# Transposing the down weights just ahead of the output product, and cutting the last absolute h into five pieces

## The chip, the cores and the metric

The kernel runs on one core of a Trainium2 chip. The metric is the device time of one execution in microseconds (us); of several executions the median counts.

## The reference, cut to what matters

An adaptive layer norm (a small two-layer adapter chosen by profile, then a normalisation with gain and bias) makes c for 8 tiles of 512 tokens by 256. A gated feed-forward with simulated quantisation follows, and its result is added to x:

```
x    = act_qdq(c)                                  # 16 bits, one scale for the whole tensor
up   = act_qdq(x @ lpbq_dequant(w_up).T)           # u
gate = act_qdq(x @ lpbq_dequant(w_gate).T)
sig  = fixed_qdq_u16(sigmoid(gate))
gate = act_qdq(gate * sig)                         # h
o    = act_qdq(gate * up)                          # the product of h and u
out  = x_in + o @ lpbq_dequant(w_down).T
act_qdq(x): scale = max(|x|) / 32767; round(x / scale) * scale
lpbq_dequant(w): the same with 4 bits, per block of 32 in a row
```

Each `act_qdq` needs the largest absolute value over all 8 tiles before its first rounded value exists. The hidden width is 768. So the work falls into stages with a global maximum between them.

## The kernel before, in words

T = 8 tiles, P = 128 partitions. A tile of c is 128 x 1024 (TE), a tile of gate, h or u is 128 x 3072 (TI), half a tile 128 x 1536 (HALF). All engines run programs written out by hand; the order within an engine is the order of the code, and engines meet at semaphores (`wait_ge`).

- **Front** (0 to 60 us): the adapter, the norm and its maximum. TensorE also transposes the gate weights.
- **Gate** (60 to 139 us): pairs of tiles p = 0 to 3 by a seven-product (Strassen-like) scheme, steps P2, P1, P6, P5, P3, P7, P4 in `gate_product` (L1397). ScalarE copies products out of PSUM (`copy_products`, L687), VectorE adds and takes maxima (L954 to L976). The up and down weights, which GpSimd quantises here (`quantise_weight`, L467 to L473), are transposed by TensorE in between (`turn_weight`, L1311), by the list `turns` (L311): after P1 of pair 2 eight blocks of 128 x 128 of the up weights; after P1 of pair 3 the last four of the up weights and four of the down weights; after P5 of pair 3 the last eight of the down weights. ScalarE copies them out (`copy_weights`, L668). The gate's maximum ends the stage (L819).
- **Up** (139 to 220 us): the product u (L1343), beside the sigmoid and h. Its maximum ends the stage.
- **Product maximum** (220 to 252 us): the largest |h * u|. Sixteen half tiles n = 0 to 15. For each, ScalarE writes |u| into one of two PSUM buffers `ua` (L766), and VectorE multiplies it with |h| and keeps the maximum (L1092). VectorE's n waits for ScalarE's n (`uabs_ok`); ScalarE's n waits for VectorE's n - 2 (`omax_ok`, as there are two buffers). |h| of tiles 0 to 6 is ready; that of tile 7 is made by ScalarE between its |u|, in pieces (L771), after the n that `LAST_HABS_AFTER` lists; VectorE makes its last quarter ahead of the loop (L1077). GpSimd rounds u (L584) and then forms four sums of the down weights (L596 to L601), needed by the fast products. TensorE has nothing to do but small products on the identity matrix that serve to bring its clock up (`keep_clock`, L1224), paced by `WARM_PACED`; then it spreads the maximum over the partitions (`spread_max`, L1331).
- **Output** (254 us to the end): VectorE rounds h * u (L1105, L1126), ScalarE widens it (L779, L794), TensorE multiplies by the down weights: tiles 0 and 1 plainly (`project_out`, L1441), then three pairs by the seven-product scheme (`multiply`, L1468), for which VectorE forms sums (L1140) and adds products to the output (L1145, L1163).

TensorE begins the fast products only when all four weight sums are there, `pe.wait_ge(wsum_ok, 4)`.

```
            for products, n in WARM_PACED:
                pe.wait_ge(omax_ok, products)
                keep_clock(n)
            spread_max()
            keep_clock(WARM[4])
```

Of the kernel before, what the change touches and what calls it, by code (L numbers as in the profile page):

```python
# [5 lines left out]
P = 128  # L6
# [8 lines left out]
BLOCK = 32  # L15
# [9 lines left out]
def adaln_ffn_kernel(nc, x, x_turned, profile, down_w, down_b, up_w, up_b, ln_g, ln_b, w_gate, w_up, w_down, out):  # L25
# [23 lines left out]
    LAST_HABS_AFTER = (1, 8, 10)  # L49
# [6 lines left out]
    WARM_PACED = ((2 * T - 5, 8), (2 * T - 3, 8), (2 * T - 2, 7), (2 * T - 1, 7))  # L56
# [27 lines left out]
    with ExitStack() as ctx:  # L84
# [210 lines left out]
        spilled = sem("spilled")  # L295
        late_hq_ok = sem("late_hq_ok")
# [14 lines left out]
        turns = [[(1, wuT, 0, 8, 6)], [(1, wuT, 8, 12, 6), (2, wdT, 0, 4, 7)], [(2, wdT, 4, 12, 6)]]  # L311
        NTURN = len(turns)
# [130 lines left out]
        def _(pool):  # L443
# [18 lines left out]
            def quantise_weight(m):  # L462

                pool.wait_ge(wscale_ok, m + 1)
                wide, fine = (v.rearrange("p (n b) -> p n b", b=BLOCK) for v in (wnat[m], wdeq[m]))
                s, inv = (wscale[:, m, k, :].rearrange("p (n a) -> p n a", a=1).to_broadcast([P, NB, BLOCK]) for k in (0, 1))
                pool.tensor_tensor(fine, wide, inv, ALU.mult).then_inc(wint_ok, 1)  # L467
                pool.wait_ge(wint_ok, 3 * m - 2)
                pool.tensor_scalar(wdeq[m], wdeq[m], 1.0, INT_ROUND, ALU.mult, ALU.add).then_inc(wint_ok, 1)
                pool.wait_ge(wint_ok, 3 * m - 1)  # L470
                pool.tensor_scalar(wdeq[m], wdeq[m], -INT_ROUND, 1.0, ALU.add, ALU.mult).then_inc(wint_ok, 1)
                pool.wait_ge(wint_ok, 3 * m)
                pool.tensor_tensor(fine, fine, s, ALU.mult).then_inc(wdeq_ok, 1)  # L473
# [121 lines left out]
            pool.wait_ge(wT_sb, sum(len(turn) for turn in turns))  # L595
# [8 lines left out]
        def _(act):  # L604
# [84 lines left out]
            for p in GPAIRS:  # L689
                for step in GCOPIES:  # L690
                    copy_products(p, step)
                    if p >= 2 and step == "P1":
                        copy_weights(p - 2)
                    if p == T // 2 - 1 and step == "P5":
                        copy_weights(NTURN - 1)
# [64 lines left out]
            for n in range(2 * T):  # L760
# [6 lines left out]
                if n in LAST_HABS_AFTER:  # L767
                    lo = TI // 4 * LAST_HABS_AFTER.index(n)
                    act.wait_ge(hq_ok, T - 1)
                    act.wait_ge(habs_ok, len(ABS_ORDER))  # L770
                    act.activation(habs(T - 1)[:, lo:lo + TI // 4], gtile(T - 1)[:, lo:lo + TI // 4], ACT.Abs, scale=col(K_H))\  # L771
                        .then_inc(habs_ok, 1)

            def widen(t, s, cuts=CUTS):
                for n in range(cuts):
                    lo, hi = cut_of(n, cuts)
                    act.wait_ge(oq16_ok, rounded(t, n) - (0 if cuts == CUTS else FIRST_CUTS - CUTS))
                    act.activation(oq32[s][:, lo:hi], turn16[s][:, lo:hi], ACT.Copy).then_inc(oq32_ok, 1)  # L779

# [21 lines left out]
        def _(dve):  # L802
# [271 lines left out]
            lo = TI // 4 * len(LAST_HABS_AFTER)  # L1074
# [4 lines left out]
            for n in range(2 * T):  # L1079
# [6 lines left out]
                if t == T - 1:  # L1086
                    dve.wait_ge(habs_ok, len(ABS_ORDER) + n % 2 + 2)
                    dve.wait_ge(habs2_ok, len(HABS_AFTER_UMAX) + 1)
# [131 lines left out]
        def _(pe):  # L1220
# [80 lines left out]
            def turn_weight(m, lo, hi, bank):  # L1301

                pe.wait_ge(wdeq_ok, m + 1)
                for n in range(lo, hi):
# [3 lines left out]
                    else:  # L1308
                        j, c = n // HC, n % HC
                        src = wdeq[m][:, I * c + P * j:I * c + P * (j + 1)]  # L1310
# [88 lines left out]
            for p in GPAIRS:  # L1399
                for step in GSTEPS:  # L1400
# [3 lines left out]
                    if p == T // 2 - 1 and step == "P5":  # L1404
                        turn_some(NTURN - 1)
# [21 lines left out]
            for products, n in WARM_PACED:  # L1427
                pe.wait_ge(omax_ok, products)
                keep_clock(n)
            spread_max()  # L1430
# [14 lines left out]
            pe.wait_ge(pair_sb, 3 + (GPLAIN + T) * NPAIR)  # L1445
            project_out(0, 0, FIRST_CUTS)
# [60 lines left out]
```

## Time and profile before

| | |
|---|---|
| median of 3 runs | 334.23 us (334.22, 334.23, 335.87) |
| the profiled execution's own time | 336.38 us |
| its span in the trace | 333.4 us |
| TensorE busy | 296.0 us, 89% |
| VectorE busy | 281.8 us, 85% |
| ScalarE busy | 195.0 us, 59% |
| GpSimd busy | 160.7 us, 48% |

The profile is of one execution. Its span leaves out some 3 us around the instructions, so its own time is larger. PE is TensorE's products, PEld its loads of weights, DVE VectorE, ACT ScalarE, POOL GpSimd, SP the queue that issues transfers.
### The profile page before, as it was taken

The numbers are of one execution on the slowest core, as the hardware profiler recorded it, in microseconds if no ns is written. First come the engines' busy times: TensorE is split into PE (matmuls) and PEld (weight loads), VectorE is DVE, ScalarE is ACT, GpSimd is POOL, SyncE is SP. The second block draws the span as 40 slices with busy tenths as digits, with TensorE's granted clock in tenths as the row PEclk, the third lists the DMA queues.
The fourth block names the chain that finished last, engine by engine and source line by source line (L and its number), as shares of the span: only waits on it lengthen the run. The fifth ranks groups of instructions, "written<-read, shape, count | busy, mean of one in ns | idle before, by whom it ended". The sixth has DMA issues, their size and how long they took to land.

```text
span 333.4 us, 2935 instructions
## 1 busy us (share of the span) xinstructions
PE 296.0 (89%) x894; PEld 153.8 (46%) x894; DVE 281.8 (85%) x366; ACT 195.0 (59%) x211; POOL 160.7 (48%) x109
## 2 busy tenths in 40 slices
PE   7769998999999999999999999930089999999996
PEld 6446677544444454444444444410077444443443
DVE  2767898949997794988999989999999997999943
ACT  2156879444547455299999978898984710403100
POOL 0685778499999920132366019999784000000000
PEclk9989999999999999999999999995569999999999
DMA  8999800000000000012417000065643006133112
GB/s 259 341 383 384 306 1 3 0 0 0 0 2 1 0 0 0 0 70 121 189 71 307 0 0 1 0 236 213 257 178 126 0 30 223 43 129 112 71 56 94
DMA packets 14030, 35.05 MB, mean 105 GB/s; under 512 B 1320, under 2 KB 7232, under 8 KB 13248
## 3 DMA queue, kind: packets, MB, share of 16 engines
q1 hardware_dynamic: 13088, 33.58, 27.4%
q10 hardware_dynamic: 928, 1.31, 1.2%
q8 instruction: 6, 0.10, 0.1%
q14 instruction: 8, 0.07, 0.1%
HBM read 24.40 MB, written 10.49 MB: 105 GB/s over the span
## 4 chain that ended last, share of the span: by engine, by line
PE 66%; DVE 19%; issue 6%; ACT 4%; DMA 2%; SPq 1%; POOL 1%; DVEq 0%; ACTq 0%; POOLq 0%
PE ps L1343 22%; PE ps L1397 20%; PE ps L1468 9%; PE ps L1441 6%; PE ps L1245 3%; DVE mx L812 3%; PE ps L1235 3%; DVE gint L1092 2%; DVE wuT L1092 2%; ACT ps L766 2%; DMA gbuf<-in_L_cond_down_w 2%; DVE gbuf L1163 2%; DVE gbuf L1140 2%; PE ps L1256 1%; DVE wuT L1126 1%
## 5 line engine op out<-in xcount | busy, mean ns | idle before, releaser
L1343 PE MATMUL ps<-ubuf,wuT 128*128 (+1 forms) x192 | 83.0, 593 | 0.0
L1343 PEld LDWEIGHTS ps<-ubuf,wuT 128*128 128x128 f32 x192 | 36.2, 190 | 45.2 <-issue 44.3
L687 ACT ACTIVATE gbuf<-ps 128x512 f32<-128x512 f32 x48 | 28.7, 597 | 22.8 <-PE ps L1397 22.7
L1224 PE MATMUL ps<-ident 128*128 128x128 f32 x122 | 18.7, 318 | 24.8 <-DVE mx L1092 22.5
L1397 PE MATMUL ps<-ubuf,gbuf 128*128 128x512 f32 x90 | 39.7, 593 | 0.5 <-DVE ubuf L936 0.5
L812 DVE TENSOR_REDUCE mx<-ubuf 128x1 f32<-128x1024 f32 (+1 forms) x31 | 34.9, 1177 | 0.4 <-ACT ubuf L707 0.2
L571 POOL TENSOR_SCALAR gbuf<-gbuf,sc 128x3072 int16<-128x3072 f32 (+1 forms) x9 | 22.8, 2540 | 17.8 <-DVE sc L832 17.0
L1397 PE MATMUL ps<-gbuf 128*128 128x512 f32 x72 | 31.4, 592 | 0.0
L1224 PEld LDWEIGHTS ps<-ident 128*128 128x128 f32 x122 | 17.7, 229 | 26.0 <-DVE mx L1092 23.0
L812 DVE TENSOR_REDUCE mx<-gbuf 128x1 f32<-128x1536 f32 x16 | 27.7, 1750 | 0.4
L1397 PEld LDWEIGHTS ps<-ubuf,gbuf 128*128 128x128 f32 x90 | 16.9, 190 | 21.3 <-issue 20.4
L457 POOL TENSOR_TENSOR gbuf<-gbuf 128x1024 f32<-128x1024 f32 x8 | 20.2, 2521 | 9.8 <-DMA gbuf<-in_L_cond_up_b 9.7
L707 ACT ACTIVATE ubuf<-ps 128x1024 f32<-128x1024 f32 x24 | 23.2, 1012 | 2.7 <-PE ps L1343 2.7
L1163 DVE SCALAR_TENSOR_TENSOR gbuf<-ps,sc,gbuf 128x512 f32<-128x512 f32 (+1 forms) x23 | 16.4, 724 | 9.1 <-PE ps L1468 9.0
L1245 PE MATMUL ps<-gbuf 128*128 128x256 f32 x64 | 17.2, 416 | 4.9 <-issue 3.5
L1397 PEld LDWEIGHTS ps<-gbuf 128*128 128x128 f32 x72 | 13.6, 190 | 16.7 <-issue 16.5
L1441 PE MATMUL ps<-ubuf,wdT 128*128 128x512 f32 (+1 forms) x52 | 20.8, 561 | 0.4 <-ACT ubuf L779 0.4
L634 ACT ACTIVATE gbuf<-gbuf,ubuf 128x256 f32<-128x256 f32 x28 | 14.5, 590 | 8.4 <-POOL ubuf L490 8.4
L1468 PE MATMUL ps<-gbuf 128*128 128x512 f32 (+1 forms) x48 | 19.0, 542 | 0.3 <-DVE gbuf L1163 0.3
L545 POOL TENSOR_SCALAR gint<-gbuf,sc 128x1536 int16<-128x1536 f32 (+1 forms) x3 | 5.9, 1973 | 27.4 <-DVE sc L832 21.7
L766 ACT ACTIVATE ps<-ubuf,sc 128x1536 int32<-128x1536 f32 x12 | 18.2, 1536 | 1.4 <-DVE mx L1092 1.0
L584 POOL TENSOR_SCALAR ubuf<-ubuf,sc 128x3072 int16<-128x3072 f32 (+1 forms) x7 | 17.2, 2459 | 2.6 <-ACT ps L766 2.4
(155 smaller groups left out, 568.4 us busy)
## 6 DMA issues: line engine op xcount, KB each, us to landing
up_spill<-ubuf SPq DMA_DIRECT2D x4, 1536.0 KB, 5.1
gbuf<-in_x SPq DMA_DIRECT2D x8, 512.0 KB, 8.1
ubuf<-in_x_turned SPq DMA_DIRECT2D x7, 512.0 KB, 8.5
ubuf<-up_spill SPq DMA_DIRECT2D x2, 1536.0 KB, 8.1
gbuf<-up_spill SPq DMA_DIRECT2D x4, 768.0 KB, 5.1
out<-gbuf SPq DMA_DIRECT2D x11, 256.0 KB, 2.0
gbuf<-in_x_turned SPq DMA_DIRECT2D x4, 512.0 KB, 4.1
gbuf<-in_x_turned SPq DMA_DIRECT2D x8, 256.0 KB, 3.7
```

What stands on the lines that cost most here:

```text
L571: pool.tensor_scalar(h16[:, 2 * TI * t + lo:2 * TI * t + hi], gtile(t)[:, lo:hi], col(K_H), -1.0, ALU.mult, ALU.mult)\
L687: act.activation(to[:, S * unit:S * (unit + 1)], ps[:, bank + unit, :], ACT.Copy).then_inc(gcopy_sb, 1)
L707: act.activation(ubuf[:, o:o + 2 * S], ps[:, 2 * q:2 * q + 2, :], ACT.Copy).then_inc(pair_sb, 1)
L766: act.activation(ua[n % 2].bitcast(I32), half_of(t, half), ACT.Abs, scale=col(K_U)).then_inc(uabs_ok, 1)
L812: return dve.tensor_reduce(o, i, axes, ALU.max, apply_absolute_value=True)
L1163: dve.scalar_tensor_tensor(to[:, lo:hi], ps[:, source, lo:hi], col(S_O), x[:, lo:hi], ALU.mult, ALU.add)\
L1224: pe.matmul(ps[:, bank, 0:P], ident[:, :], ident[:, :], start=k == 0, stop=k == n - 1)
L1245: ins = pe.matmul(ps[:, YB + 2 * (t % 2) + q // 2, H * (q % 2):H * (q % 2 + 1)], zT[t % 2][:, P * q:P * (q + 1)], wu[t], start=True, stop= ...
L1343: ins = pe.matmul(ps[:, j, :], wT[:, I * c + P * j:I * c + P * (j + 1)], ubuf[:, bass.ds(TE * position + S * c, S)], start=c == 0, stop=c ...
L1397: pe.matmul(ps[:, bank + unit, :], w, moving, start=fresh, stop=True, skip_group_check=not fresh).then_inc(gprod_ps, 1)
L1441: ins = pe.matmul(ps[:, 2 * s + c, a:b], wdT[:, H * j + P * c:H * j + P * (c + 1)], oq32[s][:, S * j + a:S * j + b], start=j == a == 0, st ...
L1468: ins = pe.matmul(ps[:, bank, lo:hi], weights[name](i), operand(p, name)[:, S * i + lo:S * i + hi], start=fresh and i == 0, stop=i == IC / ...
```

## The change

The down weights leave the list `turns`. GpSimd writes the quantised down weights directly into `wdT`. TensorE transposes them, all twelve blocks, in the stage of the product maximum, where the last seven small products of `WARM_PACED` were: after `omax_ok` has reached 15, into PSUM banks 0 to 2. ScalarE copies them back into `wdT` in three pieces after its last |u|, ahead of the first `widen`, and TensorE waits for these three copies before `project_out`. GpSimd's four weight sums now wait for the copies and for `o_ps` 1, that is for the end of the plain product of tile 0. ScalarE's part of the last |h| (the first 2304 of 3072 columns) is cut into pieces of 512, 512, 512, 512 and 256, after n = 1, 3, 5, 7 and 9, where it was three of 768 after n = 1, 8 and 10.

```
-    LAST_HABS_AFTER = (1, 8, 10)
+    LAST_HABS_AFTER = {1: (0, 512), 3: (512, 1024), 5: (1024, 1536), 7: (1536, 2048), 9: (2048, 2304)}
-    WARM_PACED = ((2 * T - 5, 8), (2 * T - 3, 8), (2 * T - 2, 7), (2 * T - 1, 7))
+    WARM_PACED = ((2 * T - 5, 8), (2 * T - 3, 8), (2 * T - 2, 7))
+        wdT_ps, wdT_sb = sem("wdT_ps"), sem("wdT_sb")
-        turns = [[(1, wuT, 0, 8, 6)], [(1, wuT, 8, 12, 6), (2, wdT, 0, 4, 7)], [(2, wdT, 4, 12, 6)]]
-        NTURN = len(turns)
+        turns = [[(1, wuT, 0, 8, 6)], [(1, wuT, 8, 12, 6)]]
...
     # GpSimd, quantise_weight
-                pool.tensor_tensor(fine, fine, s, ALU.mult).then_inc(wdeq_ok, 1)
+                made = wdT[:, :].rearrange("p (n b) -> p n b", b=BLOCK) if m == 2 else fine
+                pool.tensor_tensor(made, fine, s, ALU.mult).then_inc(wdeq_ok, 1)
     # GpSimd, ahead of the four sums
-            pool.wait_ge(wT_sb, sum(len(turn) for turn in turns))
+            pool.wait_ge(wdT_sb, NPAIR)
+            pool.wait_ge(o_ps, 1)
     # ScalarE
-                    if p == T // 2 - 1 and step == "P5":
-                        copy_weights(NTURN - 1)
...
-                    lo = TI // 4 * LAST_HABS_AFTER.index(n)
+                    lo, hi = LAST_HABS_AFTER[n]
...
+            act.wait_ge(wdT_ps, 1)
+            for b in range(NPAIR):
+                act.activation(wdT[:, 4 * P * b:4 * P * (b + 1)], ps[:, b, :], ACT.Copy).then_inc(wdT_sb, 1)
     # VectorE, half tiles 14 and 15
-                    dve.wait_ge(habs_ok, len(ABS_ORDER) + n % 2 + 2)
+                    dve.wait_ge(habs_ok, len(ABS_ORDER) + sum(lo < o + HALF for lo, _ in LAST_HABS_AFTER.values()))
     # TensorE
-                    if p == T // 2 - 1 and step == "P5":
-                        turn_some(NTURN - 1)
...
+            pe.wait_ge(omax_ok, 2 * T - 1)
+            turn_weight(2, 0, IC * HC, 0).then_inc(wdT_ps, 1)
             spread_max()
             keep_clock(WARM[4])
...
+            pe.wait_ge(wdT_sb, NPAIR)
             project_out(0, 0, FIRST_CUTS)
```

TensorE in the last two pairs of the gate. Before (L1397 is a step's product, L1311 a transpose, L1343 the first product of u):

```order
L1311 MATMUL ps<-ident,ubuf 128x128 x8
L1397 MATMUL ps<-gbuf 128x512 x12
L1397 MATMUL ps<-ubuf,gbuf 128x512 x9
L1311 MATMUL ps<-ident,ubuf 128x128 x8
L1397 MATMUL ps<-ubuf,gbuf 128x512 x6
L1311 MATMUL ps<-ident,ubuf 128x128 x8
L1397 MATMUL ps<-gint,gbuf 128x512 x3
L1397 MATMUL ps<-ubuf,gbuf 128x512 x6
L1343 MATMUL ps<-ubuf,wuT 128x512 x4
```

And now, where L1401, L1315 and L1347 are the same three lines:

```order
L1315 MATMUL ps<-ident,ubuf 128x128 x8
L1401 MATMUL ps<-gbuf 128x512 x12
L1401 MATMUL ps<-ubuf,gbuf 128x512 x9
L1315 MATMUL ps<-ident,ubuf 128x128 x4
L1401 MATMUL ps<-ubuf,gbuf 128x512 x6
L1401 MATMUL ps<-gint,gbuf 128x512 x3
L1401 MATMUL ps<-ubuf,gbuf 128x512 x6
L1347 MATMUL ps<-ubuf,wuT 128x512 x4
```

Twelve of the transposes have left the gate, four behind P1 and eight behind P5 of pair 3.

ScalarE in the stage of the product maximum. Before (L766 is |u|, L771 a piece of the last |h|, L779 the widening):

```order
L766 ACTIVATE ps<-ubuf,sc 128x1536 x2
L771 ACTIVATE gbuf<-gbuf,sc 128x768
L766 ACTIVATE ps<-ubuf,sc 128x1536 x7
L771 ACTIVATE gbuf<-gbuf,sc 128x768
L766 ACTIVATE ps<-ubuf,sc 128x1536 x2
L771 ACTIVATE gbuf<-gbuf,sc 128x768
L766 ACTIVATE ps<-ubuf,sc 128x1536
L766 ACTIVATE ps<-gbuf,sc 128x1536 x4
L779 ACTIVATE ubuf<-wuT 128x256 x2
```

And now (L783 copies the transposed down weights):

```order
L771 ACTIVATE gbuf<-gbuf,sc 128x512
L766 ACTIVATE ps<-ubuf,sc 128x1536 x2
L771 ACTIVATE gbuf<-gbuf,sc 128x512
L766 ACTIVATE ps<-ubuf,sc 128x1536 x2
L771 ACTIVATE gbuf<-gbuf,sc 128x512
L766 ACTIVATE ps<-ubuf,sc 128x1536 x2
L771 ACTIVATE gbuf<-gbuf,sc 128x256
L766 ACTIVATE ps<-ubuf,sc 128x1536 x2
L766 ACTIVATE ps<-gbuf,sc 128x1536 x4
L783 ACTIVATE wdT<-ps 128x512 x3
L779 ACTIVATE ubuf<-wuT 128x256 x2
```

The first piece (after n = 1) stands just above these rows. The pieces now follow every second |u| up to n = 9, and three copies stand between the last |u| and the widening.

TensorE at the end of that stage, before:

```order
L1331 MATMUL ps<-ident,pm 128x128
L1224 MATMUL ps<-ident 128x128 x30
L1331 MATMUL ps<-ident,pm 128x128
L1224 MATMUL ps<-ident 128x128 x7
L1441 MATMUL ps<-ubuf,wdT 128x256 x4
```

And now:

```order
L1335 MATMUL ps<-ident,pm 128x128
L1228 MATMUL ps<-ident 128x128 x23
L1315 MATMUL ps<-ident,wdT 128x128 x12
L1335 MATMUL ps<-ident,pm 128x128
L1228 MATMUL ps<-ident 128x128 x7
L1445 MATMUL ps<-ubuf,wdT 128x256 x4
```

Seven small products have given way to the twelve transposes, ahead of the spreading of the maximum.

## Rows read from the trace of the kernel before

**Rows 1.** Windows: length, busy PE, PEld, DVE, ACT, POOL, clock, DMA share, GB/s.
```profile
60.00:139.00 79.00, 78.50 (x200) 35.75 (x200) 64.78 (x74) 39.30 (x66) 54.38 (x36) 1.00 0.00 0
278.00:304.00 26.00, 26.00 (x61) 11.12 (x59) 25.32 (x21) 6.22 (x5) 0.00 (x0) 1.00 0.43 150
```
**Rows 2.** Chain of work that ended last, in order of time (start, us, what), end of the gate.
```profile
126.72 0.87 PE ps L1311 x8
```
**Rows 3.** Timeline (start, us, engine, line, what [idle before <-releaser]), gate.
```profile
126.75 0.60 ACT L687 ACTIVATE gbuf<-ps 128x512 f32<-128x512 f32 x1 [0.26 <-PE ps L1397]
130.20 1.76 DVE L960 CUSTOM_DVE_ANT_0 gbuf<-ps,gbuf 128x1536 f32<-128x1536 f32 x1 [4.59 <-PE ps L1397]
```
**Rows 4.** Timeline of the product maximum.
```profile
221.49 3.01 ACT L766 ACTIVATE ps<-ubuf,sc 128x1536 int32<-128x1536 f32 x2
223.18 1.75 DVE L1092 CUSTOM_DVE_ANT_0 wuT<-gbuf,ps 128x1536 f32<-128x1536 int16 x1
224.44 0.92 ACT L771 ACTIVATE gbuf<-gbuf,sc 128x768 int16<-128x768 f32 x1
224.86 1.75 DVE L1092 CUSTOM_DVE_ANT_0 gint<-gbuf,ps 128x1536 f32<-128x1536 int16 x1
225.26 3.00 ACT L766 ACTIVATE ps<-ubuf,sc 128x1536 int32<-128x1536 f32 x2
226.92 1.75 DVE L1092 CUSTOM_DVE_ANT_0 wuT<-gbuf,ps 128x1536 f32<-128x1536 int16 x1 [0.31 <-issue]
...
250.48 1.75 DVE L1092 CUSTOM_DVE_ANT_0 gint<-gbuf,ps 128x1536 f32<-128x1536 int16 x1
```
**Rows 5.** Timeline from the end of the product maximum to the first product.
```profile
243.16 9.23 PE L1224 MATMUL ps<-ident 128*128 128x128 f32 x60 [22.55 <-DVE mx L1092]
...
252.50 0.30 PEld L1331 LDWEIGHTS ps<-ident,pm 128*128 128x128 f32 x2 [0.30 <-DVE pm L819]
252.98 1.00 POOL L601 TENSOR_TENSOR gbuf<-wdT,gbuf 128x384 f32<-128x384 f32 x1
254.38 0.75 ACT L779 ACTIVATE ubuf<-wuT 128x256 f32<-128x256 int16 x2 [4.14 <-DVE wuT L1105]
254.94 20.85 PE L1441 MATMUL ps<-ubuf,wdT 128*128 128x256 f32 x52 [0.39 <-ACT ubuf L779]
```
**Rows 6.** Windows again, TensorE's clock near the start and in the warm-up.
```profile
22.00:24.00 2.00, 1.55 (x4) 1.31 (x5) 0.06 (x1) 0.87 (x3) 1.78 (x3) 0.51 1.08 384
50.00:52.00 2.00, 2.00 (x21) 2.00 (x19) 1.90 (x9) 2.00 (x5) 1.42 (x3) 1.00 0.00 0
243.00:247.00 4.00, 3.83 (x17) 3.57 (x17) 3.65 (x7) 3.35 (x4) 3.10 (x3) 0.50 0.22 69
247.00:248.00 1.00, 1.00 (x8) 1.00 (x9) 1.00 (x1) 1.00 (x1) 1.00 (x1) 0.84 0.97 361
```
**Rows 7.** Timeline, VectorE and GpSimd side by side in the gate.
```profile
113.56 1.27 POOL L521 TENSOR_TENSOR ubuf<-ubuf 128x512 f32<-128x512 f32 x1
113.90 2.55 DVE L966 CUSTOM_DVE_ANT_0 gbuf<-ubuf,gbuf 128x1536 f32<-128x1536 f32 x1
114.91 2.67 POOL L523 TENSOR_TENSOR gint<-ubuf 128x512 f32<-128x512 f32 x1
133.67 1.75 DVE L966 CUSTOM_DVE_ANT_0 gbuf<-ubuf,gbuf 128x1536 f32<-128x1536 f32 x1
```
**Rows 8.** Timeline of VectorE beside the plain output products.
```profile
265.21 3.54 DVE L1126 SCALAR_TENSOR_TENSOR gint<-gbuf,sc,ubuf 128x1536 int16<-128x1536 int16 x2
268.79 1.76 DVE L1140 TENSOR_TENSOR gbuf<-gint 128x1536 f32<-128x1536 int16 x1
275.83 1.28 DVE L1145 SCALAR_TENSOR_TENSOR gbuf<-ps,sc,gbuf 128x1024 f32<-128x1024 f32 x1 [0.56 <-PE ps L1441]
278.48 0.75 DVE L1163 SCALAR_TENSOR_TENSOR gbuf<-ps,sc,gbuf 128x512 f32<-128x512 f32 x1 [1.36 <-PE ps L1468]
```
**Rows 9.** Timeline of TensorE in the fast products.
```profile
304.49 2.81 PE L1468 MATMUL ps<-gbuf 128*128 128x512 f32 x6 [0.29 <-DVE gbuf L1163]
```

More of the change, by code:

```diff
@@ L767, in _ @@
                 if n in LAST_HABS_AFTER:
-                    lo = TI // 4 * LAST_HABS_AFTER.index(n)
+                    lo, hi = LAST_HABS_AFTER[n]
                     act.wait_ge(hq_ok, T - 1)
                     act.wait_ge(habs_ok, len(ABS_ORDER))
-                    act.activation(habs(T - 1)[:, lo:lo + TI // 4], gtile(T - 1)[:, lo:lo + TI // 4], ACT.Abs, scale=col(K_H))\
+                    act.activation(habs(T - 1)[:, lo:hi], gtile(T - 1)[:, lo:hi], ACT.Abs, scale=col(K_H))\
                         .then_inc(habs_ok, 1)
@@ L1071, in _ @@
             unit_step(S_HU, STEP_HU, TINY_HU)
-            lo = TI // 4 * len(LAST_HABS_AFTER)
+            lo = max(hi for _, hi in LAST_HABS_AFTER.values())
             assert lo >= HALF
@@ L1309, in turn_weight @@
                         j, c = n // HC, n % HC
-                        src = wdeq[m][:, I * c + P * j:I * c + P * (j + 1)]
+                        src = wdT[:, I * c + P * j:I * c + P * (j + 1)]
                     ins = pe.transpose(ps[:, bank + (n - lo) // 4, P * ((n - lo) % 4):P * ((n - lo) % 4 + 1)], src, ident[:, :])
```

## The prediction

> **What bounds the kernel now.** I read first the page's chain of waits, which gives the stages, then windows by stage, then the timeline around each edited place. In the gate TensorE is the bound: it is busy 78.50 of 79.00 us [rows 1], and the chain runs along it through the transposes [rows 2]; VectorE stands idle for 4.59 us before its last large addition and waits for TensorE [rows 3]. In the stage of the product maximum TensorE counts for nothing. There VectorE's sixteen multiplications (L1092) are the chain, with ScalarE's |u| (L766) at their elbow [rows 4]. In the output stage TensorE is busy 26.00 of 26.00 us [rows 1], but VectorE at 25.32 is as close: the reader should see that TensorE stalls for 0.29 us at 304.49 for a VectorE addition [rows 9], after which TensorE carries the chain to the end. So from 278 to 304 both are bounds, and a VectorE delay at 278 arrives in full at the end.
>
> The sum is made against the profiled execution, of 336.38 us with a span of 333.4. That is 2.15 above the median of 334.23. I take the difference made by the change over to the median as it is. One thing behind such a difference shows in the trace: TensorE's clock stood at 0.51 at 22 to 24 us, after it had paused [rows 6]. This lies ahead of everything that is edited, and may come or not come in any execution. A measurement of this kernel can tell about 0.5% (1.7 us) from no change.
>
> **The change part by part.**
>
> *Gate, twelve transposes less.* Eight transposes take 0.87 us of TensorE's chain, and they stand there three times, one of the three rows is shown, so one transpose costs 0.109 [rows 2]. Removed are four behind P1 of pair 3 and eight behind P5: 12 x 0.109 = **1.31 us less**. Something else would have to be late for this to fail. ScalarE's copies of P5 each end 0.26 us ahead of the next one's arrival [rows 3], and the step behind P5 needs them one by one, 2.6 us after their product; GpSimd has finished at 118.8. VectorE's idle 4.59 us shrink to 3.3 and still cover it. The end of the stage is VectorE's work behind P3, which starts 1.31 earlier. Bounds: 0 (a copy is late by just that much) to 1.31; I take 1.31. The copies that ScalarE loses here (1.5 us) lie beside TensorE and bring nothing. That GpSimd writes into another buffer costs nothing, it is the same instruction.
>
> *The last |h| in five pieces.* I model the loop with lags read from its timeline [rows 4]. VectorE can start n 1.68 us after n - 1 (223.18 to 224.86), and 1.67 after ScalarE started n (225.26 to 226.92, rounded). ScalarE can start n 1.47 after its previous |u|, plus 0.82 if a piece of 768 lies between (224.44 to 225.26), and 1.80 after VectorE started n - 2 (the 1.68, a read of the accumulator and the semaphore: the idle gaps before L766 in the timeline fit it). With pieces after 1, 8 and 10 this gives a last start (n = 15) at 250.32; the trace has 250.48 [rows 4]. A ring of two buffers can't go faster than (1.80 + 1.67) / 2 = 1.735 per half tile. ScalarE's spare time is then 1.735 - 1.47 = 0.26 per half tile, so a piece of 0.82 can't be hidden in one turn, while pieces of 512 with |u| before and behind have two turns, 0.53. For a piece of 512 I interpolate between 1.47 for 1536 and 0.82 for 768: 0.17 fixed and 0.85 ns per column, 0.60; for 256, 0.39. ScalarE's work thus grows from 2.46 to 2.79. The same model with the new list gives starts at 226.70, 230.40, 233.94, 237.62, 241.09, 244.56, 248.03 (n = 2, 4, ... 14) and a last start at 249.71: **0.61 us less**. Bounds: 0.33 more (the added work fully exposed) to 1.17 less (no piece exposed, last start 249.15 in the model). I take 0.61, as the model is within 0.16 of the trace.
>
> *The transposes before the spreading.* TensorE has spare time: it waits for VectorE's last maximum at 252.50 [rows 5]. Twelve transposes cost 1.31 at full clock, where seven small products (14 records of 0.111) cost 1.56. They start when the half tile n = 14 is done or the small products before them end. The clock rose at 247.3, 4.1 us after the small products began [rows 5, 6]; with the same 4.1 from a start at 242.9 the first 23 small products (46 records, at 0.22 before the rise and 0.111 behind it) end at 250.0, the transposes at 251.5, and the maximum comes at 251.9. Nothing is added. If the clock rises 3 us later, the same sum ends them at 252.7 and costs 0.8, of which the kernel before would lose most as well, having 60 records where this has 46 and twelve transposes. Bounds 0 to 0.8, I take 0.
>
> *Three copies on ScalarE.* Each takes 0.60, one every 0.49 from PSUM. ScalarE is idle for 4.14 us ahead of the first widening at 254.38 [rows 5]. From transposes at 251.5 the copies end at 253.2, and the widening comes at 253.8 in the new time. The cover is 0.6 us wide; if it goes, each further delay of the transposes is a delay of `project_out`. TensorE's small products of `WARM` lie in between as before. I take 0.
>
> *GpSimd's sums move behind `o_ps`.* Before, they ran at 250 to 254. The last one ended at 253.98 [rows 5], while VectorE's first rounding had started at 253.80: moving it away frees 0 to 0.18, I take **0.10 less**. Now they start at about 265.4 in the old time, where TensorE ends tile 0 (half of the 20.85 us row [rows 5]). Queued behind their end is TensorE's first fast product at 275.63. Beside them VectorE runs L1126 and L1140, all with both inputs in SBUF [rows 8]. What happens then shows in the gate [rows 7]: GpSimd's L521 ran 113.56 to 114.83, and VectorE's L966, started at 113.90, took 2.55 instead of 1.75 (as at 133.67), ending at 116.45; GpSimd's L523, issued at 114.91, took 2.67 instead of 1.27. Each waited for the other, and whoever waited came next. With a sum of 1.00 alone [rows 5], that gives: VectorE's L1126 holds until 266.9; first sum to 267.9; L1126 to 269.5; second sum to 270.4; L1140 to 272.0; third sum to 272.9; L1140 to 274.5; fourth sum to 275.4. TensorE wants it at 275.6: 0 to 0.3 of stall. VectorE is 2.1 us late by then; its idle times of 0.56 and 1.36 [rows 8] take up 1.92, and the rest, 0.15 to 0.2, goes through to the end. Stall and delay overlap, since VectorE waits for that product. **0.15 more**. Bounds: 0, and 2.5 more (below).
> The Trainium skill says the same in stronger words (SBUF — State Buffer, "Who interferes with whom"): a VectorE instruction with two SBUF inputs and a GpSimd instruction that reads SBUF exclude each other for the whole instruction, the first to issue goes first. It speaks against this change, which moves the sums away from multiplications that read one input from PSUM. By the rule alone four blocked instructions of VectorE would lose 4 us, 2.1 behind the idle time, and the sum would be 334.3.
>
> Sum: -1.31 - 0.61 - 0.10 + 0.15 = -1.87. 334.23 - 1.87 = **332.4 us**. On the profiled execution's own time that is 334.5.
>
> **The rivals.**
> - *The sums lose the contest, and TensorE waits (slower than before).* If VectorE's dense row of instructions keeps GpSimd out until L1140 ends at 272.3, the four sums need 272.3 to 276.3 at the least, and to 278.1 if the next L1140 takes its 1.75 in between. TensorE would start its fast products 0.8 to 2.5 late. At 2.5 the result is 334.23 - 2.02 + 2.5 = 334.7. It turns slower once the last sum ends past 277.6. For it: the margin at 275.4 is thin. Against: the gate shows a fair alternation [rows 7]. It would show as an idle TensorE before its first L1468.
> - *The clock falls or rises late.* The transposes take the place of the small products that keep the clock up. If they did not serve for that, the first 4.1 us of `project_out` would run at 1.2 GHz and lose 2.05: 334.4. Against it: twelve transposes lie within 50 to 52 us, and the clock stays at 1.00 [rows 6], though other products surround them.
> The Trainium skill (TensorE: Matmul & The Clock Gate, "Part 4: PE-mode transpose") has the rule that transposes do not count as activity for the clock. By it alone, this rival would be the forecast.
> - *The pieces gain nothing.* The lag of a piece has a fixed part that I can't see at 512, and the loop loses 0.33 instead: 333.3.
> - *The gate gives nothing*, because a copy or the addition behind it is late: 333.7.
> - *An execution like the slower ones of before.* With the half clock at 22 us in most executions, the median rises by the 1.6 that lie between the runs: 334.0.
> - *Better than forecast*: no exclusion and no piece exposed: 334.23 - 1.31 - 1.17 - 0.18 = 331.6.
>
> **How the numbers follow.** Forecast with its small variations (332.0 to 332.8) 0.58; the sums in TensorE's way 0.10; the clock 0.08; the pieces 0.08; the gate 0.05; the slower executions 0.05; better 0.06. The range of 331.7 to 334.2 leaves out the ends of the first two rivals and part of the better case, together below 2 in 10. Faster by over 0.5% means below 332.56: seven tenths of the forecast's share and more where the copies and clock behave, plus the better case, 0.55. Slower by over 0.5% (above 335.9) needs two rivals at once, 0.04. The rest, 0.41, is within 0.5%.
>
> **What would show it.** In the trace after: the gate's maximum (L819) 1.3 earlier; the sixteen multiplications 26.7 from first to last start instead of 27.3; the copies into `wdT` over before the first widening, with no wait of TensorE at `project_out` for them; GpSimd's sums with rows of about 1.0 to 2.7 and their last end by some 0.2 before TensorE's first fast product; L1126 and L1140 beside them longer than 1.75 to 1.81; TensorE's stall at the later addition about 0.4. The prediction is wrong if the gate does not shrink, if TensorE is idle by over half a microsecond before L1468, or if the clock is below 1.00 in `project_out`.

## The result, and the profile after

The change is faster, by 0.8%, clear of noise: a median of 332.5 us (6 executions, 331.74 to 333.79) against 334.97 for the kernel before (6 executions, 334.22 to 336.87), ratio 0.992 with a 95% interval of 0.9895 to 0.9946. The span of the profiled execution is 331.1 us, 2.3 less than before.

The gate first. The timeline of VectorE and TensorE in the kernel after (start, length, engine, line, what [idle before <-releaser]):

```profile
119.95 0.60 PE L1315 MATMUL ps<-ident,ubuf 128*128 128x128 f32 x4
120.39 5.32 PE L1401 MATMUL ps<-ubuf,gbuf 128*128 128x512 f32 x12
125.54 2.74 PE L1401 MATMUL ps<-gint,gbuf 128*128 128x512 f32 x6
...
128.32 1.76 DVE L964 CUSTOM_DVE_ANT_0 gbuf<-ps,gbuf 128x1536 f32<-128x1536 f32 x1 [3.28 <-PE ps L1401]
```

These answer to [rows 2, 3]. Four transposes are left where there were eight, the block of eight is gone, and the products follow each other without a gap. VectorE's idle time before its last large addition is 3.28 us where it was 4.59: 1.31 less, all of it TensorE's. The addition itself is 1.88 earlier; the other 0.57 come from the front (the time up to the first gate product), of which more below.

The timeline of the product maximum in the kernel after, ScalarE and VectorE:

```profile
219.62 3.01 ACT L766 ACTIVATE ps<-ubuf,sc 128x1536 int32<-128x1536 f32 x2
221.31 1.75 DVE L1096 CUSTOM_DVE_ANT_0 wuT<-gbuf,ps 128x1536 f32<-128x1536 int16 x1
222.56 0.71 ACT L771 ACTIVATE gbuf<-gbuf,sc 128x512 int16<-128x512 f32 x1
223.18 3.14 ACT L766 ACTIVATE ps<-ubuf,sc 128x1536 int32<-128x1536 f32 x2
224.83 1.75 DVE L1096 CUSTOM_DVE_ANT_0 wuT<-gbuf,ps 128x1536 f32<-128x1536 int16 x1
...
248.12 1.75 DVE L1096 CUSTOM_DVE_ANT_0 gint<-gbuf,ps 128x1536 f32<-128x1536 int16 x1
```

Against [rows 4]: a piece of 512 holds ScalarE for 0.62 (222.56 to 223.18) where one of 768 held it for 0.82, so VectorE's n = 2 starts 0.16 later than the end of n = 1 would let it (222.99 + 1.68), instead of 0.38. From the first to the last multiplication it is 26.81 us where it was 27.30.

From there to the first product, the timeline of the kernel after:

```profile
241.09 8.12 PE L1228 MATMUL ps<-ident 128*128 128x128 f32 x46 [22.34 <-DVE mx L1096]
249.04 1.47 PE L1315 MATMUL ps<-ident,wdT 128*128 128x128 f32 x12
249.91 0.17 DVE L823 TENSOR_REDUCE pm<-mx 128x1 f32<-128x16 f32 x1
250.35 0.39 PE L1335 MATMUL ps<-ident,pm 128*128 128x128 f32 x2
250.55 1.57 ACT L783 ACTIVATE wdT<-ps 128x512 f32<-128x512 f32 x3 [2.73 <-PE ps L1315]
251.55 4.19 DVE L1109 SCALAR_TENSOR_TENSOR wuT<-gbuf,sc,ubuf 128x256 int16<-128x256 int16 x7
252.13 0.75 ACT L779 ACTIVATE ubuf<-wuT 128x256 f32<-128x256 int16 x2
252.69 20.85 PE L1445 MATMUL ps<-ubuf,wdT 128*128 128x256 f32 x52 [0.39 <-ACT ubuf L779]
```

Against [rows 5]: the reader should see that TensorE's small products, its transposes and the spreading of the maximum now touch one another. The maximum was ready at 250.08 (249.91 + 0.17) and its spreading began at 250.35, that is 0.27 later; before, it began at 252.51, 0.06 behind its maximum (252.28 + 0.17). In the stage as a whole 0.11 us stay of that. The copies into `wdT` end at 252.12, just as the first widening starts at 252.13: the 0.6 us by which the prediction had them ready ahead of it are used up, but they cost nothing. The widening starts 0.58 after the first rounding started, as before the change.

GpSimd's sums and VectorE beside them, kernel after:

```profile
262.96 4.28 DVE L1130 SCALAR_TENSOR_TENSOR gint<-gbuf,sc,ubuf 128x1536 int16<-128x1536 int16 x2
263.39 2.23 POOL L598 TENSOR_TENSOR gbuf<-wdT 128x384 f32<-128x384 f32 x1 [15.85 <-PE ps L1445]
265.70 2.39 POOL L600 TENSOR_TENSOR gbuf<-wdT,gbuf 128x384 f32<-128x384 f32 x1
267.27 2.44 DVE L1144 TENSOR_TENSOR gbuf<-gint 128x1536 f32<-128x1536 int16 x1
269.81 2.36 DVE L1144 TENSOR_TENSOR gbuf<-gbuf,wuT 128x1536 f32<-128x1536 f32 x1
270.52 2.51 POOL L603 TENSOR_TENSOR gbuf<-wdT,gbuf 128x384 f32<-128x384 f32 x1
272.10 1.27 DVE L1149 SCALAR_TENSOR_TENSOR gbuf<-ps,sc,gbuf 128x1024 f32<-128x1024 f32 x1
273.08 0.49 PEld L1473 LDWEIGHTS ps<-gbuf,wdT 128*128 128x128 f32 x2 [0.37 <-POOL gbuf L603]
273.38 5.31 PE L1473 MATMUL ps<-gbuf,wdT 128*128 128x512 f32 x12
274.96 1.27 DVE L1149 SCALAR_TENSOR_TENSOR gbuf<-ps,sc,gbuf 128x1024 f32<-128x1024 f32 x1
276.22 0.75 DVE L1167 SCALAR_TENSOR_TENSOR gbuf<-ps,sc,gbuf 128x512 f32<-128x512 f32 x1
```

The same load of weights in the kernel before, which waited for no sum:

```profile
275.20 0.19 PEld L1468 LDWEIGHTS ps<-gbuf,wdT 128*128 128x128 f32 x1 [0.24 <-issue]
```

Against [rows 8]: the sums stretch from 1.00 to 2.2 to 2.5 us, VectorE's instructions beside them from 1.75 to 2.4. The last sum ends at 273.03, TensorE begins its fast products at 273.38, with no idle time. The margin is thinner than these 0.35 us: the load of the first fast product waited for the sum and was issued at 273.08, where 2.25 earlier than before would be 272.95. It took 0.19 and was done at 273.27, 0.11 ahead of its product. VectorE's two idle times (0.56 and 1.36) have vanished from its rows, and its addition at 276.22 starts 2.26 earlier than before, as everything else there.

To compare kernels I cut every trace at the same eight starts. The stages come out the same to 0.02 us in all traces unless a kernel edits them, except for the front and for the time from the last multiplication to the first rounding, which runs from 3.31 to 3.43 (more below). Lengths in us:

| stage | before | after |
|---|---|---|
| front, to the first gate product | 60.35 | 59.78 |
| gate, to the reduction of its maximum (L819; L823) | 78.56 | 77.25 |
| up, to the first multiplication | 84.27 | 84.28 |
| first to last multiplication | 27.31 | 26.81 |
| last multiplication to the first rounding | 3.32 | 3.43 |
| first rounding to the first output product | 1.14 | 1.14 |
| output products of tiles 0 and 1 | 20.69 | 20.69 |
| first fast product to the end | 57.74 | 57.74 |

So the change itself is worth -1.31 - 0.50 + 0.11 = -1.70 us within the span. The medians moved by 2.5, and the interval of the ratio is 1.8 to 3.5 us. That left something to find.

### The profile page after: what moved, and what is told of

Same layout as the page of the kernel before. It is cut to its first block and busy times, and to the rows that moved or that the text cites. A ratio compares the mean times of both kernels' runs of the same rounds, so it can differ in the third digit from the quotient of the medians.

```text
span 331.1 us, 2913 instructions
## 1 busy us (share of the span) xinstructions
PE 297.4 (90%) x880; PEld 154.8 (47%) x880; DVE 284.2 (86%) x366; ACT 195.4 (59%) x214; POOL 165.5 (50%) x109
## 3 DMA queue, kind: packets, MB, share of 16 engines
q10 hardware_dynamic: 928, 1.31, 1.2%
## 5 line engine op out<-in xcount | busy, mean ns | idle before, releaser
L1347 PE MATMUL ps<-ubuf,wuT 128*128 (+1 forms) x192 | 83.0, 593 | 0.0
L1347 PEld LDWEIGHTS ps<-ubuf,wuT 128*128 128x128 f32 x192 | 36.2, 190 | 45.3 <-issue 44.4
L1401 PE MATMUL ps<-ubuf,gbuf 128*128 128x512 f32 x90 | 39.7, 593 | 0.5 <-DVE ubuf L940 0.5
L1401 PE MATMUL ps<-gbuf 128*128 128x512 f32 x72 | 31.4, 592 | 0.0
L1401 PEld LDWEIGHTS ps<-ubuf,gbuf 128*128 128x128 f32 x90 | 16.9, 190 | 21.3 <-issue 19.9
L457 POOL TENSOR_TENSOR gbuf<-gbuf 128x1024 f32<-128x1024 f32 x8 | 19.0, 2374 | 10.7 <-DMA gbuf<-in_L_cond_up_b 10.7
L1401 PEld LDWEIGHTS ps<-gbuf 128*128 128x128 f32 x72 | 13.6, 190 | 16.7 <-issue 16.4
L1249 PE MATMUL ps<-gbuf 128*128 128x256 f32 x64 | 16.4, 401 | 2.7 <-issue 1.6
L766 ACT ACTIVATE ps<-ubuf,sc 128x1536 int32<-128x1536 f32 x12 | 18.2, 1534 | 0.4
```

Of the source, the lines that this page charges most:

```text
L457: pool.tensor_tensor(xb[t % 2].rearrange("p (q h) -> p q h", q=Q), xs[t].rearrange("p (q h) -> p q h", q=Q), bu[t].rearrange("p (a h) -> p ...
L766: act.activation(ua[n % 2].bitcast(I32), half_of(t, half), ACT.Abs, scale=col(K_U)).then_inc(uabs_ok, 1)
L1347: ins = pe.matmul(ps[:, j, :], wT[:, I * c + P * j:I * c + P * (j + 1)], ubuf[:, bass.ds(TE * position + S * c, S)], start=c == 0, stop=c ...
L1401: pe.matmul(ps[:, bank + unit, :], w, moving, start=fresh, stop=True, skip_group_check=not fresh).then_inc(gprod_ps, 1)
```

## The experiments

The ratios are against executions of the kernel before on the same chip. There are three such sets: one (335.25 us, 25 executions) beside `move_only`, `pieces_only`, `sums_late_only` and `warm_less`, a second (335.51, 23) beside `gate_doubled`, `sums_early` and `warm_transposes`, and a third (335.21, 23) beside the three kernels at the end.

**The move without the pieces** (`move_only`).

```
-    LAST_HABS_AFTER = {1: (0, 512), 3: (512, 1024), 5: (1024, 1536), 7: (1536, 2048), 9: (2048, 2304)}
+    LAST_HABS_AFTER = {1: (0, 768), 8: (768, 1536), 10: (1536, 2304)}
```

> The change without its new pieces (three of 768 after n = 1, 8, 10). My theory: the change's gain is the sum of two independent parts, 1.31 us in the gate and 0.5 in the product maximum, and the 0.58 by which the front ended earlier in the trace after is chance. Then this is 1.2 to 1.3 faster than before (ratio 0.996 to 0.9965), the stage from the first to the last multiplication (L1096) stays at 27.3 us, and the time from the first gate product to the gate's maximum is 1.3 shorter. Rival: the move also makes the front shorter for good; then it is 1.8 or more faster, with the front 0.5 shorter than in the other kernels of this call. Second rival: transposes and copies at the end of the maximum take the gain back; then it is within 0.5 of before.

Measured: 332.15 us, ratio 0.9917 (0.9886 to 0.9948). In its trace the gate is 77.25, the multiplications 27.31, the last multiplication to the rounding 3.33, the front 60.52. The stages are as my theory had them, and the front of this one trace is long; but the time is 2.8 lower than before by the ratio (3.1 by the medians), not 1.3. Neither theory stands as written.

**The pieces without the move** (`pieces_only`): the kernel before with the new list, and VectorE's waits and its own part adapted to it.

```
-    LAST_HABS_AFTER = (1, 8, 10)
+    LAST_HABS_AFTER = {1: (0, 512), 3: (512, 1024), 5: (1024, 1536), 7: (1536, 2048), 9: (2048, 2304)}
```

> The kernel before with only the five pieces. My theory: the sixteen multiplications take 26.8 us from first to last start instead of 27.3, all else as before, 0.5 faster (ratio 0.9985). Rival: the pieces free more than the loop shows, because the rest of the change's 2.5 us came from them; then 1.0 or more faster. Second rival: without the move the loop's gain is lost in waiting for the small products of the warm-up; then 0.2 or less.

Measured: 334.68 us, ratio 0.9987 (0.9965 to 1.0009), multiplications 26.81, all other stages but the front as before. As expected, 0.5.

**The gate's transposes made twice** (`gate_doubled`): in the kernel before, sixteen more transposes at the two places in pair 3.

```
                 for m, _, lo, hi, bank in turns[r]:
+                    if r:
+                        turn_weight(m, lo, hi, bank)
                     ins = turn_weight(m, lo, hi, bank)
```

> The kernel before with the eight transposes after P1 and the eight after P5 of pair 3 made twice, sixteen more of 0.109 us. Theory (TensorE bounds the gate there): 1.74 us slower, all of it between the first gate product and the gate's maximum. Rival (ScalarE's copies or VectorE bound that place, and the 1.3 saved are from elsewhere): under 0.9 slower.

Measured: 336.46 us, ratio 1.0028 (1.0001 to 1.0055). The chain of waits in its trace (start, length, what):

```profile
120.76 1.75 PE ps L1311 x16
122.51 5.15 PE ps L1399 x12
127.66 1.75 PE ps L1311 x16
129.41 2.59 PE ps L1399 x6
```

The gate is 80.31 where it was 78.56: 1.75 more, 0.109 for each of sixteen. So TensorE is the bound at this place in both directions, with twelve transposes less and with sixteen more. The time itself, 0.9 more with an interval up to 1.8, doesn't contradict it.

**The sums late, and nothing else** (`sums_late_only`).

```
             pool.wait_ge(wT_sb, sum(len(turn) for turn in turns))
+            pool.wait_ge(o_ps, 1)
```

> The kernel before, where GpSimd's four weight sums also wait for the end of tile 0's plain product, as in the change; nothing else moved. Theory: each sum waits for a VectorE instruction with two SBUF inputs and the next one of those waits for the sum (rows of 2.2 to 2.5 us for sums, 2.3 to 2.5 for L1126 and L1140), but VectorE's idle 1.92 us before the first fast addition takes it up: the first rounding (L1105) up to 0.1 earlier, the rest unchanged, time within 0.2 of before. Rival: the delay goes through to the end, 0.5 to 2 slower. Rival: the first rounding gains 0.2 and so does the end.

Measured: 335.35 us, ratio 1.0014 (0.9989 to 1.0038). The timeline of GpSimd and VectorE in it:

```profile
265.52 2.23 POOL L597 TENSOR_TENSOR gbuf<-wdT 128x384 f32<-128x384 f32 x1 [15.69 <-PE ps L1442]
...
265.08 4.28 DVE L1127 SCALAR_TENSOR_TENSOR gint<-gbuf,sc,ubuf 128x1536 int16<-128x1536 int16 x2
269.40 2.44 DVE L1141 TENSOR_TENSOR gbuf<-gint 128x1536 f32<-128x1536 int16 x1
...
278.35 0.75 DVE L1164 SCALAR_TENSOR_TENSOR gbuf<-ps,sc,gbuf 128x512 f32<-128x512 f32 x1
```

The same stretched rows without the move, and the same stages behind them: the output products of tiles 0 and 1 take 20.68, the rest 57.73. The time from the first rounding to the first product stays 1.14, so moving the sums away from the rounding frees nothing. The time from the last multiplication to the rounding is 3.40 instead of 3.32; the next but one experiment shows why.

**The sums early** (`sums_early`), in the change.

```
             pool.wait_ge(wdT_sb, NPAIR)
-            pool.wait_ge(o_ps, 1)
```

> The change without GpSimd's wait for o_ps: the four sums start right after the copies into wdT, beside VectorE's first roundings (L1109, two SBUF inputs each). Theory: each sum of 1.0 us holds up a rounding on the path from the maximum to the first product; four sums against short roundings of 0.34 to 0.66 us delay the widening by 1 us or more for the first pieces, and project_out's start or its first products by 0.5 to 1.5: 0.5 to 1.5 slower than the change. Rival: the copies end only at 252.1, and TensorE's pace hides the roundings' delay: within 0.2 of the change.

Measured: 334.48 us, ratio 0.9963 (0.994 to 0.9985). Timeline of GpSimd, VectorE and TensorE:

```profile
252.30 1.29 POOL L597 TENSOR_TENSOR gbuf<-wdT 128x384 f32<-128x384 f32 x1 [3.94 <-ACT wdT L782]
...
252.25 7.16 DVE L1108 SCALAR_TENSOR_TENSOR wuT<-gbuf,sc,ubuf 128x256 int16<-128x256 int16 x7
...
250.95 0.49 PE L1334 MATMUL ps<-ident,pm 128*128 128x128 f32 x2 [0.35 <-DVE pm L822]
...
255.99 19.15 PE L1444 MATMUL ps<-ubuf,wdT 128*128 128x512 f32 x44 [0.49 <-ACT ubuf L778]
```

Seven roundings take 7.16 us instead of 4.19 in the kernel after. TensorE waits 0.49 once and more in small gaps, and the output products of tiles 0 and 1 take 21.59 instead of 20.69: 0.90 lost, as the theory had it (0.5 to 1.5), and TensorE's pace does not hide it. Without the wait for `o_ps` half of the gain in the span is gone.

**Fewer small products** (`warm_less`), in the change.

```
-    WARM_PACED = ((2 * T - 5, 8), (2 * T - 3, 8), (2 * T - 2, 7))
+    WARM_PACED = ((2 * T - 5, 8), (2 * T - 3, 8), (2 * T - 2, 4))
```

> The change with four small products instead of seven ahead of the transposes. Theory: in the trace after the clock rose 5.6 us after the small products began, these were behind, and the transposes ended too late for the maximum by 0.1 us; with three fewer (0.33 us at full clock) that 0.1 is gone, so 0 to 0.15 faster than the change and about 1.8 faster than before, with the spreading of the maximum 0.23 us after the last multiplication's end as in the kernel before. Rival: fewer small products let the clock fall or rise later; then the first products of project_out run at 1.2 GHz and it is 1 us or more slower than the change.

Measured: 332.85 us, ratio 0.9917 (0.9889 to 0.9946). TensorE in its trace:

```profile
241.40 6.47 PE L1228 MATMUL ps<-ident 128*128 128x128 f32 x40 [22.34 <-DVE mx L1096]
248.57 1.53 PE L1315 MATMUL ps<-ident,wdT 128*128 128x128 f32 x12 [0.70 <-DVE mx L1096]
250.45 0.49 PE L1335 MATMUL ps<-ident,pm 128*128 128x128 f32 x2 [0.35 <-DVE pm L823]
```

TensorE now waits 0.35 for the maximum, and the stage from the last multiplication to the rounding is 3.32: the 0.11 are gone. But here the clock also came back sooner, 3.2 us behind the start of the small products against 5.6 in the change's trace, so this run alone can't say which of the two did it. The other traces can (one record is one pass of TensorE, a small product is two, a transpose one; all in us):

| kernel | records ahead of the spreading | clock back after | last multiplication to first rounding |
|---|---|---|---|
| before | 60 | 4.1 | 3.32 |
| sums_late_only | 60 | 5.4 | 3.40 |
| the change | 46 + 12 | 5.6 | 3.43 |
| move_only | 46 + 12 | 5.7 | 3.33 |
| warm_transposes | 46 + 12 | 5.7 | 3.35 |
| sums_early, pad_tensor | 46 + 12 | 3.2, 3.3 | 3.32 |
| warm_less | 40 + 12 | 3.2 | 3.32 |
| seven_less | 46 | 5.5 | 3.32 |

`sums_early` has all the small products of the change, an early clock, and no loss. `sums_late_only` has none of the transposes, a late clock, and loses 0.08. No trace with an early clock loses anything. So the 0.11 come with a late clock, which the kernel before meets too, and not with the three products, and the move as such costs nothing here when the clock comes back early. `move_only` and `warm_transposes`, late as well, lose only 0.01 and 0.03; why they lose less is not shown. No cost shows from having fewer small products. By time `warm_less` can't be told from the change.

**Transposes only, in the warm-up** (`warm_transposes`), in the change.

```
                 pe.wait_ge(omax_ok, products)
-                keep_clock(n)
+                for k in range(2 * n):
+                    pe.transpose(ps[:, 6, 0:P], ident[:, :], ident[:, :])
```

> The change with each small product of the paced warm-up replaced by two transposes of the identity (46 in all), so that TensorE does only transposes from the half tile n = 10 to the spreading of the maximum. Theory A (transposes count for the clock like products): the clock rises as in the change, 4 to 6 us after the start, and the time is within 0.3 of the change. Theory B (they don't count): the clock stays at 1.2 GHz through the transposes and for about 4 us of project_out, which then runs at half pace: 1.5 to 3 us slower than the change.

Measured: 332.24 us, ratio 0.9903 (0.9872 to 0.9935). Windows of its trace (length, busy PE, PEld, DVE, ACT, POOL, clock, DMA share, GB/s):

```profile
239.00:241.00 2.00, 0.82 (x4) 0.82 (x5) 2.00 (x3) 1.63 (x2) 1.15 (x2) 0.50 0.50 209
243.00:245.00 2.00, 2.00 (x11) 1.75 (x10) 2.00 (x3) 1.63 (x2) 1.53 (x2) 0.50 0.98 332
245.00:247.00 2.00, 2.00 (x17) 2.00 (x16) 1.79 (x3) 1.84 (x2) 1.63 (x2) 0.79 0.48 178
247.00:249.00 2.00, 2.00 (x21) 2.00 (x19) 1.97 (x4) 0.00 (x0) 0.00 (x0) 1.00 0.00 0
```

TensorE did nothing but transposes from 240.2, and its clock rose to 2.4 GHz between 245 and 247 and stayed. Theory A holds; the time (332.24) is within 0.3 us of the change's. The Trainium skill's rule that transposes don't count as activity (TensorE: Matmul & The Clock Gate, "Part 4: PE-mode transpose") is not what this chip does for these fp32 transposes of 128 x 128; the measurement decides.

**What is outside the span.** Each execution's record gives its time and its span. Their difference (us) shows what the stages couldn't:

| kernel | executions | difference, most | large ones |
|---|---|---|---|
| before, first set | 25 | 2.06 | 7 of 2.9 to 3.4 |
| before, second set | 23 | 2.03 | 10 of 2.9 to 3.5 |
| pieces_only | 12 | 1.97 | 2.9, 3.1 |
| sums_late_only | 12 | 2.02 | 2.9, 3.1, 3.1 |
| gate_doubled | 12 | 1.88 | 3.5 |
| the change | 6 | 1.80 | none |
| move_only, warm_less, sums_early, warm_transposes | 32 | 1.78 to 1.81 | none |

All kernels with the move have 1.8 and never a large one. The small differences of the others scatter from 1.75 to 2.25. In the traces the last event of the clean-up behind the last instruction comes at 2.19 us in kernels without the move and 1.92 to 1.95 with it, and the profiled executions with a large difference (before: 336.38 - 333.4 = 3.0; pieces_only: 335.24 - 332.1 = 3.1; pad_tensor, below: 333.0 - 330.1 = 2.9) have one more instruction fetch, 2.2 us behind the end, that none of the other nine traces has. The move leaves TensorE's program 14 products and 14 loads shorter. Three kernels tested that.

`seven_less`, from the kernel before; TensorE's program is as short as in the change.

```
-    WARM_PACED = ((2 * T - 5, 8), (2 * T - 3, 8), (2 * T - 2, 7), (2 * T - 1, 7))
+    WARM_PACED = ((2 * T - 5, 8), (2 * T - 3, 8), (2 * T - 2, 7))
```

> The kernel before without the last seven small products of the paced warm-up (TensorE then has fourteen products and loads fewer, as in the change, and nothing in their place). So far the time outside the span (time minus span) was 1.8 us in all executions of kernels with the move, and 2.0, or 2.9 to 3.5 in about three of ten, in those without it; the traces of two of the latter show a last instruction fetch after the end. Theory L (the length of TensorE's program decides it): the time outside the span becomes 1.8 in every execution, with no stage of the kernel itself shorter, so 0.5 faster on average. Theory S (it has to do with the semaphores or ScalarE's program that the move changes): it stays as before, 2.0 and 3.1.

`pad_tensor`: the change with seven idle-time products, which bring the program back to its old length.

```
             spread_max()
+            keep_clock(7)
             for products, n in WARM_PACED:
```

> The change with seven more small products right behind the spreading of u's maximum, where TensorE is idle. Theory L: TensorE's program is as long again as before the change, and the time outside the span goes to 2.0, and to 2.9 to 3.5 in some three of ten executions; the stages stay as in the change, so 0.5 slower than the change on average. Theory S: it stays at 1.8.

`two_semaphores`, from the kernel before.

```
         spilled = sem("spilled")
+        wdT_ps, wdT_sb = sem("wdT_ps"), sem("wdT_sb")
```

> The kernel before with two more semaphores, allocated where the change allocates its two, and never used. Theory L: the time outside the span stays at 2.0 and about 3.1, time as before. Theory S: it becomes 1.8 in every execution.

Measured (before, third set: 335.21 us, 23 executions, difference 2.04 with 6 large ones of 2.9 to 3.7):

| kernel | time, ratio (interval) | difference, most | large ones | last event |
|---|---|---|---|---|
| seven_less | 335.38, 1.0006 (0.9993 to 1.0018) | 1.77 | none of 12 | 1.92 |
| pad_tensor | 332.86, 0.993 (0.9911 to 0.9949) | 2.03 | 2.9, of 6 | 2.19 |
| two_semaphores | 335.14, 0.999 (0.9972 to 1.0008) | 1.97 | 2.8, 3.1, of 10 | 2.07 |

The difference followed the length of TensorE's program both ways, so theory L holds for these two lengths, and semaphores don't do it. That more length always means more is not shown: `gate_doubled`, with 16 products and 16 loads more than before, has 1.88 in most executions and one large in 12. In time the 0.5 expected of `pad_tensor` can't be seen: it is 0.7% faster than before, the change 0.8%, and the intervals overlap.

`seven_less` was not faster: its spans are long, 333.51 on average against 332.81 of the kernel before, though every stage in its trace behind the front is as before. What varies is the front. Taking from each span what its kernel needs behind the first gate product (273.02 us before, 271.33 in the change, and so on from the traces), the front took 58.4 to 61.1 us from execution to execution (61.7 once, in `sums_early`), in all kernels. On average it was 59.74, 59.90 and 59.79 before in the three sets, 59.40 in the change, 59.14 in `move_only`, 60.41 in `sums_early`, and 60.49 in `seven_less`. So `seven_less` gained 0.6 outside the span and lost 0.7 in the front.

One cause shows, TensorE's clock. TensorE pauses somewhere between 19 and 23 us in every trace. The same eight products behind the pause, in `move_only` and then in `warm_transposes`:

```profile
22.40 3.65 PE L1249 MATMUL ps<-gbuf 128*128 128x256 f32 x8 [3.03 <-issue]
...
22.46 1.96 PE L1249 MATMUL ps<-gbuf 128*128 128x256 f32 x8 [3.16 <-issue]
```

The pause is as long, but in the first the clock had fallen to 1.2 GHz (0.62 and 0.53 from 22 to 24 and 24 to 26 us) and in the second it had not (1.00 in both). The next L1239 starts at 25.88 against 24.26, 1.62 later, and the front is 60.52 against 58.88: nothing takes the loss up. Of the twelve traces, eight fell here, as that of before [rows 6], and have fronts of 60.09 to 60.62; four did not, and have 58.86 to 59.78 (in `pad_tensor` the clock was low at 8 us instead). The pause was 2.8 to 3.2 us in the eight, and 1.1, 1.1, 2.5 and 3.2 in the four, so its length does not decide alone. None of the edits touches this stage.

## Why the prediction was right

**The gate** was predicted at -1.31 and measured at -1.31, and its two-sided test gave 0.109 us per transpose again. ScalarE's lost copies brought nothing, VectorE's idle time covered the rest (3.28, predicted 3.3).

**The five pieces** were predicted at -0.61 and measured at -0.50. The interpolated length of a piece was 0.02 short (0.62 for 0.60), and the piece of 256 counted 0.57 with the wait behind it where I had 0.39. With these two lengths my model gives -0.53; it was 0.16 short of the trace before and is 0.2 short now. The rival that pieces gain nothing is out.

**The transposes and copies ahead of the product** were taken at 0, with 0 to 0.8 as bounds; they lost 0.11 in the trace after, and nothing in `sums_early`, `warm_less` and `pad_tensor`. The step that was mis-sized is the clock's return: I put it 4.1 us behind the start of the small products, as in [rows 6], and in the trace after it came 5.6 us behind (241.09 to 246.7). One trace was no measure of it: in the twelve it came 3.1 to 5.7 us behind. The small products were then behind their pace, and the transposes queued behind them; the cover of 0.6 that I gave the copies was gone in that trace. The clock rival (lost products at 1.2 GHz) is out, by the direct test.

**The sums away from the first rounding** were taken at -0.10 and gave 0. I had let the first rounding wait for the end of GpSimd's last sum, 0.18 behind its start. It takes 0.48 us in the trace before and 0.48 in the change, where GpSimd is idle. That was a cause read from two rows lying side by side.

**The sums beside the output products** were taken at +0.15 and cost 0. The alternation was as worked out: a last sum predicted for 275.4 in the old time ended at 275.28 (273.03 + 2.25). TensorE's wish came earlier than I had it, though: I had counted to the product at 275.6, and what waits is the load ahead of it, which came 0.13 late and still 0.11 ahead of its product. VectorE was 2.02 late at its first large addition of the output (272.10; 2.25 earlier than before would be 270.08) where I had 2.1, and its idle time of 1.92 with the small gaps took all of it. The Trainium skill's lock rule (SBUF — State Buffer, "Who interferes with whom") agrees with these rows in that the two engines held each other up; the sum of 334.3 that I derived from it, with four VectorE instructions blocked in full, does not, since VectorE lost 0.6 to 0.7 on three of them. The rival in which GpSimd is kept out, and the kernel is slower than before, is out: whoever waits gets its turn.

**The sum** was -1.87 and the span's parts give -1.70. That the median of 332.5 lies on the forecast of 332.4 is in part luck, from two misses that offset each other. The forecast started from 334.23, and the kernel before stood at 334.97 once more executions were in (335.21 to 335.51 in the three sets). The real difference was nearer 2.5, and I had no term for two things: 0.24 us outside the span in most executions, and about 1.1 us more in some three of ten (0.3 on average), both gone with the shorter program of TensorE. With them the parts make -2.2, which the interval (1.8 to 3.5) holds. For `move_only` the means close: 335.11 - 332.64 = 2.47, of which 1.3 are the gate, 0.56 outside the span and 0.60 its shorter fronts. My statement that the difference of 2.15 between the profiled execution and the median could be the clock at 22 us was half right: a fall there costs about 1.6, as shown above, and that execution also had the extra fetch behind its end. The rival of slower executions was not one of the change: they come with the kernel before as well.

What stays open: why the clock falls at 22 us in most of these executions and did not in `warm_transposes` after as long a pause, and whether that is why the front is longer in some kernels' executions than in others' (0.7 on average between `seven_less` and before, with 12 and 23 executions); only the profiled executions show their clock at that place. Open too is why a shorter program for TensorE saves a fetch at the end. There the length was varied at four values (14 products and 14 loads less than before, 20 and 20 less in `warm_less`, as before, and 16 and 16 more in `gate_doubled`).

## What to carry to other kernels

Here a side task on the bounding engine cost exactly its own length (0.109 us for each transpose, with twelve fewer and with sixteen more), so such a task is worth moving to a stage in which that engine idles. Then look for what else ends late there, here small warm-up products that are not yet done when the clock comes back late. When two traces differ by a tenth of a microsecond, look for the same loss in traces without the edit before giving it to the edit. Two rows side by side are no proof of a wait: a kernel that removes the one tells. Where time and span differ by an amount that comes and goes, read the difference of the two for every execution before giving a gain to an edit.

## What the runs showed of the hardware

- TensorE's clock rose to 2.4 GHz on transposes alone: 46 of the identity and nothing else from 240.2 us, and the clock rose between 245 and 247 (`warm_transposes`).
- A fall of the clock to 1.2 GHz behind a pause of 3.03 us made eight products take 3.65 us instead of 1.96 and the front 1.64 us longer; behind a pause of 3.16 us in another execution the clock did not fall (`move_only`, `warm_transposes`).
- The time outside the span was 1.8 us in 50 of 50 executions of kernels with the shorter TensorE program, and 2.0 in most and 2.8 to 3.7 in the others with the longer one, with an instruction fetch 2.2 us behind the end in the three traces where it was large and in none of the other nine.
- GpSimd's additions (1.00 alone) and VectorE's instructions with two inputs from SBUF (1.75 alone) took turns: 2.2 to 2.5 and 2.4 each, with a VectorE loss of 0.6 to 0.7 each (the change). Against short VectorE instructions (256 or 512 columns) the same four additions took 1.06 to 1.45, and VectorE lost 3.0 us over seven (`sums_early`).
